# A gated cross-attention block with three experts: roundings, statistics and bank use of the first turns in another order

## The diff under test

Nothing of what is computed changes, but where it stands.

- ScalarE rounds the last four chunks of W1 in the second turn at two other places (two behind the counting of rows and ahead of the first exponential, two behind the first half of the first expert); the third chunk of Wq is rounded ahead of the context's copy. The counting of h's rows of duo 0 moves into the second turn, the silu roundings of the second turn into the third.
- The norms of W2 are summed in bank 7, not bank 6.
- VectorE does the mask search ahead of the second half of x's statistics; in the first turn it splits one chunk of WO before the scores, inverts the first sums behind the last scores, takes the norms of W1 behind the output, and splits the first chunks of W1 behind x1.
- TensorE has two and three fills in the lead around the first norms and three, not six, behind x's transposes; in the first turn the fills and the norms of W1 stand elsewhere. GpSimd makes the key numbers earlier.

```diff
--- before.py
+++ after.py
@@ -50,7 +50,7 @@
     + [("O0", 0, "this"), ("O1", 2, "this"), ("xT0", 1, "next"), ("xT1", 3, "next"), ("vnorm", 4, "next"), ("late", 7, "third")]
     + [("gram_down", 6, "prep"), ("up4", 6, "prev"), ("up5", 7, "prev"), ("Q0", 1, "next"), ("Q1", 3, "next")]
     + [("dn0", 5, "prev"), ("rank", 4, "prev"), ("dn1", 1, "prev"), ("dn2", 3, "prev"), ("dn3", 6, "prev")]
-    + [("W0", 0, "this"), ("W1", 2, "this"), ("dn4", 5, "prev"), ("dn5", 7, "prev"), ("norms_down", 6, "prep")]
+    + [("W0", 0, "this"), ("W1", 2, "this"), ("dn4", 5, "prev"), ("dn5", 7, "prev"), ("norms_down", 7, "prep")]
 )
 
 LEAD_PLAN = (
@@ -594,6 +594,13 @@
             g.memset(mask_halves[:], 0).then_inc(halves_cleared, 1)
             made(g.memset(ident[:], 0.0))
             keep(ident[:], ALU.not_equal, 1.0, 0, [[-1, P]], 1)
+            for half in range(2):
+                rows = slice(HALF * half, HALF * (half + 1))
+                g.iota(key_down[rows], [[-1, KH]], base=KEYS - KH * half, channel_multiplier=0,
+                       allow_small_or_imprecise_dtypes=True)
+                last = g.iota(key_up[rows], [[1, KH]], base=1 + KH * half, channel_multiplier=0,
+                              allow_small_or_imprecise_dtypes=True)
+            made(last)
             g.memset(minus_half[:], -0.5)
             g.memset(eps_col[:], LN_EPS)
             g.memset(minus_one[:], -1.0)
@@ -603,13 +610,6 @@
             g.affine_select(out=half_ident[:], in_=half_ident[:], compare_op=ALU.not_equal, fill=1.0, base=0,
                             pattern=[[0, J], [-1, HALF]], channel_multiplier=1)
             keep(pair_ident[:].rearrange("p (a q) -> p a q", a=2), ALU.not_equal, 1.0, 0, [[0, 2], [-1, NQ]], 1)
-            for half in range(2):
-                rows = slice(HALF * half, HALF * (half + 1))
-                g.iota(key_down[rows], [[-1, KH]], base=KEYS - KH * half, channel_multiplier=0,
-                       allow_small_or_imprecise_dtypes=True)
-                last = g.iota(key_up[rows], [[1, KH]], base=1 + KH * half, channel_multiplier=0,
-                              allow_small_or_imprecise_dtypes=True)
-            made(last)
             for t in (g_KB, g_VB):
                 g.memset(t[:], 0.0)
             made(g.memset(VB[:], 0.0))
@@ -774,7 +774,7 @@
                                            bias=bias[:, k:k + 1], scale=unscale)
                     return ins
 
-                def round_act(i, src):
+                def round_act(i, src, D=D):
 
                     e, half = divmod(i, 2)
                     for at, part in ring_parts(D - 1):
@@ -782,11 +782,11 @@
                                             scale=scale[:, N_ACT + e:N_ACT + e + 1])
                     last.then_inc(act_hi, 1)
 
-                def round_silu():
+                def round_silu(D=D):
 
                     for i in (4, 5):
                         sca.wait_ge(acted, 2 * (D - 1) + i - 3)
-                        round_act(i, silu_u[:, i % 2])
+                        round_act(i, silu_u[:, i % 2], D)
 
                 def turned_x():
                     for u in range(2):
@@ -824,6 +824,12 @@
                     a.activation(QT[:, :, 2 * i:2 * i + 2, :].rearrange("p b c q -> p c b q"),
                                  bank[BANK[f"Q{i}"]][:, 0:4 * U].rearrange("p (c b q) -> p c b q", c=2, b=NB),
                                  ACT.Copy, scale=un_q[:, 0:1]).then_inc(free, 1)
+
+                def count_rows(N):
+
+                    for u in range(2):
+                        sca.wait_ge(h_ready, 2 * N + u + 1)
+                        a.activation(h_abs[:, u, :], h[:, u, :], ACT.Abs, accum_out=h_sum[:, u:u + 1]).then_inc(h_summed, 1)
 
                 def gate_exps():
                     sca.wait_ge(logits_ready, D)
@@ -844,10 +850,11 @@
                     round_weights(WQ, WQ + 2, 1)
                     turned_x()
                     sca.dma_start(w_slots[:, W1 + AHEAD:W2 + AHEAD, :], w1).then_inc(w1_loaded, 16)
+                    round_weights(WQ + 2, WQ + 3, 1)
                     return
                 if turn.kind == "lead":
                     turned_context()
-                    round_weights(WQ + 2, WO, 1)
+                    round_weights(WQ + 3, WO, 1)
                     values()
                     queries(0)
                     queries(1)
@@ -865,6 +872,9 @@
                         full(sca, turn, f"hT{u}")
                         a.activation(hT[:, 0, :, u, :], bank[BANK[f"hT{u}"]][:, 0:KC * U].rearrange("p (k t) -> p k t", k=KC),
                                      ACT.Copy, scale=LN_SCALE).then_inc(hT_hi, 1)
+                if turn.second:
+                    count_rows(D - 1)
+                    round_weights(W1 + 2 * KC, W1 + 2 * KC + 2, 3)
                 if turn.kind == "first":
                     exps(0)
                     turned_context()
@@ -876,6 +886,8 @@
                     normalise(1)
                 elif turn.this:
                     exps(0)
+                    if turn.third:
+                        round_silu(1)
                     exps(1)
                 if turn.next and turn.kind == "mid":
                     values()
@@ -887,6 +899,8 @@
                         gate_exps()
                     for i in (0, 1):
                         up(i, ACT.Tanh, b1_sb[:, 0, :], un_up[:, 0:1]).then_inc(bank_free[BANK[f"up{i}"]], 1)
+                        if turn.second and i == 0:
+                            round_weights(W1 + 2 * KC + 2, W2, 3)
                     for i in (0, 1):
                         taken(sca, turn, f"up{i}")
                         round_act(i, act_t[:, i])
@@ -902,8 +916,6 @@
                     take_probs(3)
                 if turn.next and turn.kind == "mid":
                     normalise(D + 1)
-                if turn.second:
-                    round_weights(W1 + 2 * KC, W2, 3)
                 if turn.this:
                     def window(n, first_key, last):
                         sca.wait_ge(g_pe, n * G_PE + 2)
@@ -951,21 +963,18 @@
                 if turn.prev and not turn.second:
                     round_silu()
                 if turn.kind == "first":
-                    round_weights(W1, W1 + 2 * KC, 3)
+                    round_weights(W1, W1 + AHEAD, 3)
                 if turn.this:
                     for u in range(2):
                         sca.wait_ge(ln2_rstd, 2 * D + u + 1)
                         a.activation(h[:, u, :], x1[:, u, :], ACT.Identity, bias=ln2_r[:, u, 2:3],
                                      scale=ln2_r[:, u, 1:2]).then_inc(h_ready, 1)
                     if turn.kind == "first":
+                        round_weights(W1 + AHEAD, W1 + 2 * KC, 3)
                         queries(0)
                         queries(1)
-                    for u in range(2):
-                        sca.wait_ge(h_ready, 2 * D + u + 1)
-                        a.activation(h_abs[:, u, :], h[:, u, :], ACT.Abs, accum_out=h_sum[:, u:u + 1]).then_inc(h_summed, 1)
-                if turn.second:
-                    round_silu()
-
+                    if turn.kind != "first":
+                        count_rows(D)
             body(Turn("lead", -1), opening=True)
             sca.wait_ge(verdict_ready, 1)
             one_window = sca.value_load(verdict_i[0:1, 1:2], min_val=0, max_val=1)
@@ -1032,16 +1041,16 @@
             v.memset(ends[:], -1.0)
             v.memset(verdict[:], 0.0)
             dve.wait_ge(x_loaded, 16)
-            for u in range(2):
-                norm_stats(u, x_sb, ln1_st, ln1_mv, ln1_stats, ln1_mean, u + 1)
+            norm_stats(0, x_sb, ln1_st, ln1_mv, ln1_stats, ln1_mean, 1)
             dve.wait_ge(halves_loaded, 32)
-            dve.wait_ge(setup_pool, 5)
+            dve.wait_ge(setup_pool, 3)
             step(v.tensor_tensor_reduce(seen_at, key_down, mask_halves[:], 1.0, 0.0, ALU.mult, ALU.max, ends[:, 0:1]))
             step(v.tensor_tensor_reduce(seen_at, key_up, mask_halves[:], 1.0, 0.0, ALU.mult, ALU.max, ends[:, 1:2]))
             dve.wait_ge(rows_counted, 1)
             step(v.tensor_scalar(row_any[:], row_count[:], 0.0, None, ALU.is_gt))
             v.tensor_scalar(ends[0:NQ, 2:3], row_any[:], -1.0, None, ALU.mult).then_inc(ends_ready, 1)
             v.tensor_copy(row_any_bf[:], row_any[:]).then_inc(row_any_ready, 1)
+            norm_stats(1, x_sb, ln1_st, ln1_mv, ln1_stats, ln1_mean, 2)
             dve.wait_ge(ends_turned, 1)
 
             first, last, none = verdict[:, 0:1], verdict[:, 1:2], verdict[:, 2:3]
@@ -1309,8 +1318,10 @@
                     scales(1, N_O, N_W1)
                     dve.sem_inc(scales_ready, 1)
                     value_norm()
-                if turn.kind == "first" and not turn.general:
-                    attention_norm()
+                if turn.kind == "first":
+                    if not turn.general:
+                        attention_norm()
+                    split_weights(WO, WO + 1)
```

(35 more changed lines are left out.)

## The computation

```python
# x: (32, 56, 512), ctx: (32, 1500, 512), mask: (56, 1500)
n = layernorm(x)
query, key, value = n @ w_q.T, ctx @ w_k.T, ctx @ w_v.T    # 32 query heads, 8 key/value groups, head size 16
scores = einsum("bghnd,bgsd->bghns", query, key) / 4
attention = softmax(where(mask, scores, lowest))
x = x + tanh(g_xattn) * ((attention @ value) @ w_out.T)

h = layernorm(x)
ratio = mean(abs(h[:, 16:])) / (mean(abs(h[:, :16])) + 1e-8)        # one number for each sequence
gate = softmax(concat(h, ratio) @ gate_w + gate_b)
top_val, top_idx = top_k(gate, 2); top_val /= sum(top_val) + 1e-8
pre[e] = h @ w1[e] + b1[e]                                   # three experts, 512 x 512
act = tanh(pre[0]), gelu(pre[1]), silu(pre[2])
out[e] = act[e] @ w2[e] + b2[e]
x = x + tanh(g_ffn) * sum_i top_val[i] * out[top_idx[first row, i]]
```

## Baseline

| | before |
|---|---|
| median of 3 runs | 437.65 us (437.32 to 438.81) |
| profiled execution, its time and its span | 439.23 us, 437.5 us |
| TensorE (PE) busy | 417.6 us, 95% |
| VectorE (DVE) busy | 312.2 us, 71% |
| ScalarE (ACT) busy | 232.4 us, 53% |
| GpSimd (POOL) busy | 172.4 us, 39% |
| mean granted TensorE clock | 0.987 |
| TensorE busy in the first 13.1 us | 8.49 us |
| TensorE busy from 123 to 150 us | 27.00 us |
| TensorE busy from 150 to 400 us | 247.68 us |

### Profiler output for the unedited kernel

How to read it: one execution, slowest core, us unless ns; L and a number is a source line. 1 busy time by engine, 2 the same in 40 slices (tenths; PEclk the granted TensorE clock), 3 DMA queues, 4 the chain that set the end, 5 groups by cost and what they waited for, 6 DMA issues and landing times.

```text
span 437.5 us, 9579 instructions
## 1 busy us (share of the span) xinstructions
PE 417.6 (95%) x3557; PEld 326.6 (75%) x3557; DVE 312.2 (71%) x831; ACT 232.4 (53%) x478; POOL 172.4 (39%) x263
## 2 busy tenths in 40 slices
PE   7798989899999999999999999999999999999995
PEld 6787889777877579955998569976897569755952
DVE  4579987788989468574858569486858478495784
ACT  3557568965874057821587135942695046713720
POOL 7413115002551685016650566208240584039170
PEclk9899999899999999999999999999999998999999
DMA  8888130203020013101311004101200012001101
GB/s 277 295 318 253 31 107 1 49 3 96 15 47 4 24 50 110 48 3 35 101 26 48 2 26 132 46 6 30 79 4 7 3 36 97 1 1 44 50 2 53
DMA packets 24252, 28.00 MB, mean 64 GB/s; under 512 B 14888, under 2 KB 15112, under 8 KB 23688
## 3 DMA queue, kind: packets, MB, share of 16 engines
q1 hardware_dynamic: 23768, 21.03, 17.0%
q10 hardware_dynamic: 432, 6.30, 3.7%
HBM read 19.40 MB, written 3.67 MB: 53 GB/s over the span
## 4 chain that ended last, share of the span: by engine, by line
PE 68%; DVE 15%; ACT 7%; POOL 5%; issue 3%; DMA 2%; SPq 1%; DVEq 0%; POOLq 0%
PE bank L1606 18%; PE bank L1608 18%; PE bank L1607 18%; PE bank L1585 3%; PE bank L1617 3%; DVE w_slots L1018 2%; PE bank L1650 2%; PE bank L1636 2%; DVE probs L1124 2%; DVE top L1121 2%; POOL w_slots L665 1%; PE bank L1656 1%; POOL w_slots L671 1%; ACT act_t L773 1%; ACT act L781 1%
## 5 line engine op out<-in xcount | busy, mean ns | idle before, releaser
L1606 PE MATMUL bank<-hT,w_slots 128*128 128x224 f16 x384 | 101.1, 263 | 2.0 <-DVE w_slots L1018 1.9
L1608 PE MATMUL bank<-hT,w_slots 128*128 128x224 f16 x384 | 101.1, 263 | 0.0
L1607 PE MATMUL bank<-hT,w_slots 128*128 128x224 f16 x384 | 101.0, 263 | 0.0
L665 POOL TENSOR_TENSOR w_slots<-b_sb,tile_coefs 128x512 f32<-128x512 f32 x39 | 41.1, 1055 | 119.8 <-DMA tile_coefs<-coefs 117.8
L1608 PE MATMUL bank<-w_slots,act 128*128 128x512 f16 x168 | 63.7, 379 | 0.0
L1607 PE MATMUL bank<-w_slots,act 128*128 128x512 f16 x168 | 63.7, 379 | 0.0
L1606 PE MATMUL bank<-w_slots,act 128*128 128x512 f16 x168 | 63.7, 379 | 0.0
L958 ACT ACTIVATE h<-x,ln_r 112x512 f32<-112x512 f32 x16 | 13.0, 813 | 91.4 <-POOL ln_r L709 91.4
L679 POOL TENSOR_TENSOR probs<-probs,sum_rec 112x512 f32<-112x512 f32 x30 | 30.6, 1050 | 48.8 <-DVE sum_rec L1135 48.8
L1606 PEld LDWEIGHTS bank<-hT,w_slots 128*128 128x128 f16 x384 | 39.1, 102 | 3.2 <-issue 2.3
L1157 DVE SCALAR_TENSOR_TENSOR tile_rows<-bank,tile_coefs,tile_rows 128x512 f32<-128x512 f32 x39 | 28.3, 748 | 17.6 <-PE bank L1608 12.6
(11 more groups left out here) (228 smaller groups left out, 971.0 us busy)
## 6 DMA issues: line engine op xcount, KB each, us to landing
w_slots<-w ACTq DMA_DIRECT2D x2, 3072.0 KB, 12.3
x_sb<-x SPq DMA_DIRECT2D x8, 448.0 KB, 4.6
xr<-x SPq DMA_DIRECT2D x8, 448.0 KB, 4.3
out<-tile_rows SPq DMA_DIRECT2D x14, 256.0 KB, 2.0
ctx_sb<-ctx_rows SPq DMA_DIRECT2D x32, 64.0 KB, 2.9
VB<-v_sb SPq DMA_DIRECT2D x128, 4.0 KB, 1.8
w_slots<-wq SPq DMA_DIRECT2D x1, 1024.0 KB, 6.6
w_slots<-wo SPq DMA_DIRECT2D x1, 1024.0 KB, 8.9
```

The costliest lines, as they stand in the source:

```text
L665: g.tensor_tensor((b2_part if e else b2_sum)[:, u, :], b2_sb[:, e, :], tile_coefs[:, turn.tiles[u] % ROW_TILES, e:e + 1].broadcast_to([P, ...
L1606: t.matmul(dst, left(0), right(0), start=start and i == 0, stop=False)
L1607: t.matmul(dst, left(0), right(1), start=False, stop=False)
L1608: last = t.matmul(dst, left(1), right(0), start=False, stop=stop and i == len(pairs) - 1)
```

## Measured

The edit saved 1.2% of the run time.

| | before | after |
|---|---|---|
| median of 4 runs each | 437.54 us (437.32 to 438.81) | 432.37 us (432.07 to 432.89) |
| ratio, 95% interval | | 0.9875 (0.9859 to 0.989) |
| profiled execution, its time and its span | 439.23 us, 437.5 us | 432.67 us, 431.0 us |
| TensorE busy | 417.6 us | 415.3 us |
| mean granted TensorE clock | 0.987 | 0.994 |

The change makes the kernel faster by 1.25%. The profiled execution of before was one of its slower ones, so the two spans differ by 6.5 us where the medians differ by 5.2.

The account below looks back on a forecast made before the run. TensorE sets the pace (417.6 of 437.5 us busy), so only its waits and slow stretches can be won. Terms 3.2 + 1.0 + 0.8 + 1.2 = 6.2 us give 431.4 us, range 428.5 to 435.5.

Parts of the forecast that it names:

- ScalarE's roundings of W1's last third, moved into its idle places: Second turn: moving these roundings removes TensorE's wait and the slow stretch after it; 3.7 us, discounted to 3.2.
- The wait: Second turn: TensorE's 1.9 us wait for the last third of W1 should go.
- the clock's part: Second turn, stretch from 80.14 us: mean clock 0.93 read as 3.6 us at half speed, costing 1.8 us.
- The lead: Start of the kernel: earlier verdict and kept clock, limited by Wq's roundings and the context; 1.2 us in all.
- The step held: Start: fills before x's transposes should keep the clock from the 0.81 of 13.10 to 21.00 us, which costs 1.5 us.
- the earlier verdict: Start: moving the second half of x's statistics behind the mask search brings the verdict some 0.65 us forward.
- The bank and the first turn: W2's norms leave the next context's bank, removing a 1.3 us wait; with VectorE's first-turn reordering, about 1.0 us.
- should let about 1.0 us of this stage through: First turn, VectorE nearly full: splitting a WO chunk before the scores and taking x1 before W1's splits lets 1.0 us through.
- The third turn: Silu roundings no longer stand ahead of the context's copy: 0.8 us, half of the 1.6 two such waits cost.
- The strongest way to slower: Second turn: counting and rounding before the first exponential delay probabilities, TensorE falls to half clock; near 439.5 us; slower: 0.04.

## Looking back

### Why the prediction was right, and which terms were off

The time came to 432.37 us; 431.4 was predicted, from 428.5 to 435.5. Way and size were right. Of the 6.2 us that were counted, 5.2 were measured. Two of the four terms were too large, by 0.7 and 1.3 us, and two too small, by 0.4 and 0.3; that they partly cancel is luck.

**The main cause: ScalarE's roundings of W1's last third, moved into its idle places.** TensorE had waited 1.91 us for these weights at the silu expert of the second turn. With the roundings moved, the wait is 0. The kernel before with this move alone took 435.82 us against 438.23, ratio 0.9941: 2.4 to 2.6 us, close to half of the gain. Undoing it alone in the kernel after gave 434.3 us, 1.5 us more by the medians and 2.0 by the ratios. The prediction counted 3.7 us and discounted them to 3.2: 1.9 for the wait and 1.8 for a stretch of 25.86 us behind it with a mean clock of 0.93. The wait was right: 2.05 us won between the gelu and the silu expert.

Mis-sized was the clock's part, the price of that stretch, in which TensorE fell to half speed for a while (a spell). About 0.5 us is left for it in the medians, and the fastest executions of the two kernels are 2.0 us apart (437.32 and 435.29 us), the wait alone. The sum had taken one profiled execution of 439.23 us for the kernel, whose median was 437.65. Both profiles of the kernel before, of executions of 439.23 and 438.95 us, have the spell; but six of its seventeen executions on the second chip took 437.60 us or less at a granted clock of 0.994 or 0.995, the others 438.11 us and more at 0.986 to 0.991. One spell less in the six would fit, but none of them was profiled. Why the spell comes stays open too. With matmuls put into the old kernel's wait one profile has no spell there, and the silu expert took 4.61 us in place of 6.26; but the median fell only from 438.23 to 437.71 us, ratio 0.9994 (0.9981 to 1.0006), and five of twelve executions still took 438.23 us and more at clocks of 0.986 to 0.991. A run that keeps the wait and surely loses the spell is missing.

**The lead: 1.6 us, counted as 1.2.** The old lead put back alone in the kernel after gave 434.42 us against 432.85 on the same chip. The step held: in the five profiles with the new lead the clock from 13.10 to 21.00 us is 1.00, in the five with the old one 0.64 to 0.82, and in the pair on the same chip the queries start 1.45 us later with the old lead. The fills, the order on VectorE and the rounding of Wq's third chunk were put back together, so which of them keeps the clock is not shown. The smaller part of it, the earlier verdict, came to less than the 0.65 us counted: in the profiles the verdict's last step began at 10.42 in place of 11.31 us, 0.65 us better once x's arrival, 0.24 us earlier in that execution, is taken off, but the normalised x came at 11.82 in place of 12.23 us, by the same account 0.17 us better. GpSimd, which computes its scale, had been given its own work in another order and began this at 10.11 us, not 8.67.

**The bank and the first turn: counted as 1.0 us, worth about nothing.** This is the step that failed: "should let about 1.0 us of this stage through". TensorE's wait for the bank of W2's norms did go, but that wait stood on no path of its own. The second turn's scores, sums and scaled probabilities hang on VectorE, and GpSimd began to scale them 24.59 us after the first output product with the new bank (41.08 to 65.67), 24.77 us after it with the old one (41.99 to 66.76). TensorE, 1.5 us earlier at the context (13.31 us behind its first output product, not 14.82), waited 0.28 and 0.43 us for the probabilities. With the norms put back in the old bank the wait of 1.37 us returned, those waits vanished, and the same stage was 0.17 us longer; the times, 432.99 us against 432.37 and 432.85, do not tell the two kernels apart. The rest went in the first turn itself: VectorE takes W1's norms between the output and WO's last chunks, so TensorE met a new wait of 0.39 us in the middle of the first output product, and that product with its second half took 5.80 us in place of 5.21. From the first output product to the second turn's gelu expert the kernel after needs 27.21 us, before needed 26.93: 0.3 us lost. The prediction had named the limit itself, that the first turn's VectorE is nearly full, and VectorE was busy 13.46 of 14.12 us from the first output product to the second turn's context in the profile of before. What it got wrong is the size of what comes through: it trusted the new order of VectorE's work with 1.0 us, and that order brought none.

**The third turn: 1.1 us in the trace, counted as 0.8.** With the silu roundings behind the first exponential, the context's copy no longer came late: 0.83 us of waiting gone, and 0.25 us less of waiting for the probabilities. No run isolates this part. With the others it makes up nearly the whole: 2.5 + 1.6 + 1.1 - 0.3 = 4.9 us of 5.2, where the first two are from times and the last two from one pair of profiles.

The strongest way to slower, that counting rows and rounding two chunks ahead of the second turn's first exponential delays the probabilities, did not come about: ScalarE had finished them and waited 0.38 us for the first scores.

### What to carry to other kernels

Before counting a wait of the busiest engine as a gain, look what the engine that feeds its next wait is doing: a wait is worth what is left after that one, here 0.17 of 1.37 us for a bank, but all of 1.9 us for weights that an idle engine could make earlier. Work for a later stage belongs where its engine is idle in the timeline, with its dependence met, even if that is one stage earlier. And compare the profiled execution's own time and granted clock with those of the other executions before a cost seen in it is carried into a sum, or a spell that is missing from it is taken for the work of an edit.

### What the runs showed of the hardware

Half-speed spells of TensorE are not tied to long waits alone. An idle wait of 1.91 us was followed by half clock in both profiles of the kernel before: in the first, from 81.0 to 84.3 us, the matmuls of 224 columns start 0.19 us apart, not 0.10. Waits of 1.27 us, of 1.37 us (the norms back in the old bank) and of 1.11 us (late roundings) were followed by full clock. But in the same kernel a spell of the same kind, from 361.0 to 364.1 us, came in one of two profiles, with the same waits ahead of it in both and none over 0.43 us in the 20 us before. A good part of its cost was taken up: a mean clock of 0.66 over 5 us makes some 1.7 us lost (an estimate), but from 365 to 370 us the other profile has 1.02 us of waits for the scaled probabilities, and this one has none.

GpSimd's selects took 1.01 us each where they had taken 0.29 and 0.28, when the new order put them beside VectorE's mask search. GpSimd's timeline of after:

```profile
6.05 1.01 POOL L610 TENSOR_SCALAR_AFFINE_SELECT half_ident<-half_ident 56x128 bf16<-56x128 bf16 x1
7.02 1.01 POOL L591 TENSOR_SCALAR_AFFINE_SELECT pair_ident<-pair_ident 56x112 bf16<-56x112 bf16 x1
```

VectorE's timeline of after at that time:

```profile
5.97 0.94 DVE L1047 CUSTOM_DVE_ANT_0 w_slots<-w_slots,mask_halves 128x750 f32<-128x750 f32 x1
...
6.95 0.94 DVE L1048 CUSTOM_DVE_ANT_0 w_slots<-w_slots,mask_halves 128x750 f32<-128x750 f32 x1
```

The two searches fill 5.97 to 7.89 us and each reads two tensors of SBUF. The Trainium skill says in its GPSIMD Engine Reference, section "1. Specifications", that GpSimd's interfaces to SBUF are shared with VectorE, with contention when a VectorE instruction has two SBUF inputs. The trace agrees: the same selects were 3.5 times as long, and VectorE's searches kept their 0.94 us.
